# Causal mask of the rope attention added by VectorE instead of by TensorE products; probability copies on ScalarE; another order within a head pair

**Profiler page.** How to read it: one execution, slowest core, us unless ns; L and a number is a source line. 1 busy time by engine, 2 the same in 40 slices (tenths; PEclk the granted TensorE clock), 3 DMA queues, 4 the chain that set the end, 5 groups by cost and what they waited for, 6 DMA issues and landing times.

```text
span 1516.9 us, 27018 instructions
## 1 busy us (share of the span) xinstructions
PE 1366.9 (90%) x10138; PEld 1053.2 (69%) x10138; DVE 934.9 (62%) x2299; ACT 772.3 (51%) x2000; POOL 374.8 (25%) x402
## 2 busy tenths in 40 slices
PE   5998999899989997789999999999899999899974
PEld 4777778686868686567766766767667677667652
DVE  3346353635544564789677777776685786686633
ACT  3342433324241421477667476677576676676731
POOL 1113122203121320423222312332232232223000
PEclk8799999999999999799999999999999999999995
DMA  6510000000000000201101101111011011001000
GB/s 182 81 49 29 1 1 2 0 1 1 1 1 1 1 2 0 84 29 57 43 36 43 50 35 40 39 63 50 15 57 43 29 57 57 29 36 49 16 0 14
DMA packets 38480, 50.20 MB, mean 33 GB/s; under 512 B 7696, under 2 KB 19792, under 8 KB 37968
## 3 DMA queue, kind: packets, MB, share of 16 engines
q1 hardware_dynamic: 36736, 47.16, 9.5%
q10 hardware_dynamic: 1616, 1.32, 0.3%
HBM read 10.70 MB, written 4.19 MB: 10 GB/s over the span
## 4 chain that ended last, share of the span: by engine, by line
PE 33%; DVE 13%; ACT 9%; issue 3%; POOL 2%; DMA 0%; SPq 0%; DVEq 0%; POOLq 0%; PEldq 0%
PE bank L1643 7%; PE bank L1595 6%; PE bank L1625 6%; ACT r_prob L1709 4%; DVE r_ntop L1819 4%; PE bank L1669 4%; PE bank L1578 3%; PE bank L1574 2%; DVE r_by_cos L1810 2%; ACT r_probT L1725 1%; DVE r_kT L1801 1%; ACT r_straight L1700 1%; POOL r_crossed L1756 1%; DVE r_xn L224 1%; ACT r_ctxT L1720 1%
## 5 line engine op out<-in xcount | busy, mean ns | idle before, releaser
L1709 ACT ACTIVATE r_prob<-bank,r_ntop 128x512 f32<-128x512 f32 (+3 forms) x512 | 264.4, 526 | 260.7 <-DVE r_ntop L1819 259.2
L1819 DVE TENSOR_REDUCE r_ntop<-bank 128x1 f32<-128x512 f32 (+3 forms) x512 | 220.5, 482 | 55.6 <-PE bank L1603 54.7
L1756 POOL TENSOR_TENSOR r_crossed<-r_crossed,rope_sb 128x512 f32<-128x512 f32 x128 | 174.6, 1367 | 215.3 <-DMA r_crossed<-r_straight 215.0
L1595 PE MATMUL bank<-r_kT,r_qT 64*128 64x256 f32 (+1 forms) x1536 | 196.0, 374 | 29.5 <-ACT r_prob L1709 29.4
L1625 PE MATMUL bank<-ident,r_prob 128*128 128x128 f32 x1280 | 188.5, 283 | 9.2 <-DVE r_probT L1839 5.6
L1595 PEld LDWEIGHTS bank<-r_kT,r_qT 64*128 64x128 f32 x1536 | 128.3, 191 | 68.9 <-issue 62.3
L1625 PEld LDWEIGHTS bank<-ident,r_prob 128*128 128x128 f32 x1280 | 143.0, 142 | 41.8 <-issue 17.6
L1643 PE MATMUL bank<-r_probT,r_vals 128*64 128x512 f32 (+3 forms) x1024 | 151.7, 438 | 0.0
L1180 ACT ACTIVATE prob<-shifted 128x392 f32<-128x392 f32 x64 | 34.5, 539 | 209.8 <-DVE shifted L1325 209.8
L1340 DVE COPY z<-bank 128x512 f32<-128x512 f32 x128 | 81.4, 678 | 96.5 <-PE bank L1009 96.5
L1256 POOL TENSOR_TENSOR prob<-prob,inv 128x392 f32<-128x392 f32 x64 | 54.4, 850 | 348.8 <-DVE inv L1332 348.8
(11 more groups left out here) (245 smaller groups left out, 2366.0 us busy)
## 6 DMA issues: line engine op xcount, KB each, us to landing
r_crossed<-r_straight SPq DMA_DIRECT2D x256, 128.0 KB, 2.0
wqkv_sb<-in_L_attn_a_w_qkv_dram SPq DMA_DIRECT2D x1, 1536.0 KB, 7.8
wide<-in_L_attn_b_wqkv_dram SPq DMA_DIRECT2D x3, 512.0 KB, 3.5
out_dram<-x SPq DMA_DIRECT2D x6, 256.0 KB, 2.8
unmixed<-cmat SPq DMA_DIRECT2D x8, 128.0 KB, 3.1
wide<-unmixed SPq DMA_DIRECT2D x1, 1024.0 KB, 4.9
mixed<-wide SPq DMA_DIRECT2D x1, 1024.0 KB, 4.5
cmat<-mixed SPq DMA_DIRECT2D x8, 128.0 KB, 6.0
```

The source lines that it names most:

```text
L1595: nc.tensor.matmul(dst[e][:, at + lo:at + hi], qT[rows[e], p, t * P:(t + 1) * P], kT[rows[e], p, lo:hi], start=(at + lo == 0), stop=False, ...
L1709: ins = nc.scalar.activation(prob[:, p % 2, e, OFF[t]:OFF[t] + w], SB[sring.slot((p, n, e))][:, at:at + w], ACT.Exp, bias=ntop[:, p % 2, e ...
L1756: nc.gpsimd.tensor_tensor(crossed[:, g % C, :], crossed[:, g % C, :], rope_sb[:, 1, :], ALU.mult)\
L1819: ins = nc.vector.tensor_reduce(ntop[:, p % 2, e, t:t + 1], SB[sring.slot((p, n, e))][:, at:at + w], AX_X, ALU.max, negate=True)
```

**Old kernel.**

- time, median of three runs: 1517.89 us (1517.88 to 1518.11)
- the profiled execution: 1518.67 us, of which the span of the trace is 1516.9 us
- busy over the span: PE 1366.9 us (90%), PEld 69%, DVE 934.9 us (62%), ACT 772.3 us (51%), POOL 25%
- busy from 1100 to 1200 us, in the rope stage: PE 94.13 us, PEld 69.26 us, DVE 74.56 us, ACT 68.82 us, POOL 29.74 us
- waits of PE's score products for ACT's exponentials, 700 to 1400 us: 20.1 us in 12 waits
- waits of DVE's row maxima for PE, 700 to 1400 us: 40.1 us in 58 waits
- waits of DVE's scaled context for PE, 700 to 1400 us: 68.4 us in 37 waits
- waits of DVE for the output projection, 700 to 1400 us: 41.3 us in 7 waits

**Computes.**

```python
qkv = jnp.einsum('bsh,hf->bsf', x, wqkv).reshape(b, s, 3, H, D)
q, k, v = (qkv[:, :, 0], qkv[:, :, 1], qkv[:, :, 2])
q = rope_alternate(q, pos)
k = rope_alternate(k, pos)
q = q / jnp.sqrt(jnp.float32(D)).astype(q.dtype)
logits = jnp.einsum('bqhd,bkhd->bhqk', q, k)
causal = jnp.where(jnp.tril(jnp.ones((s, s), dtype=bool))[None, None], 0.0, NEG_INF).astype(logits.dtype)
probs = jax.nn.softmax(logits + causal, axis=-1)
ctx = jnp.einsum('bhqk,bkhd->bqhd', probs, v).reshape(b, s, H * D)
return jnp.einsum('bsf,fh->bsh', ctx, wo)
```

**Patch.** The twelve bf16 products of a pair that add the causal block go. In their place VectorE adds a float32 mask to the diagonal blocks in PSUM ahead of the maxima of each head's group and waits on a semaphore of its own for that add. The copy of t3 goes from VectorE to ScalarE. In `STEP`, f0 and r go ahead of t0 and q0, and f1 ahead of q1. The bf16 mask and its preparation, a load and a copy at the start, go as well; a float32 mask of 128 x 128 is loaded straight into its tile.

```diff
-            T_ON_ACT = [True, True, True, False, True]
+            T_ON_ACT = [True, True, True, True, True]
...
-            STEP = ["x", "s0", "t0", "q0", "r", "f0", "s1", "t1", "t2", "q1", "f1", "v", "s2", "q2", "t3", "t4"]
+            STEP = ["x", "s0", "f0", "r", "t0", "q0", "s1", "t1", "t2", "f1", "q1", "v", "s2", "q2", "t3", "t4"]
...
                                 for e in range(2):
-                                    nc.tensor.matmul(dst[e][:, at + lo:at + hi], qT[rows[e], p, t * P:(t + 1) * P],
-                                                     kT[rows[e], p, lo:hi], start=(at + lo == 0), stop=False,
-                                                     skip_group_check=True)
+                                    ins = nc.tensor.matmul(dst[e][:, at + lo:at + hi], qT[rows[e], p, t * P:(t + 1) * P],
+                                                           kT[rows[e], p, lo:hi], start=(at + lo == 0), stop=True,
+                                                           skip_group_check=True)
+                                    if hi == w and t == SROWS[n][-1]:
+                                        sring.fill(ins, (p, n, e))
                             at += w
-                        last = SROWS[n][0] * P
-                        for a in range(2):
-                            for e in range(2):
-                                into = dst[e][:, last:at].rearrange("p (m k) -> p m k", k=P)[:, :, a * DH:P]
-                                ins = nc.tensor.matmul(into, causal16[rows[e], 0, a, :],
-                                                       over(causal16[rows[e], 1, a, a * DH:P], len(SROWS[n])),
-                                                       start=False, stop=(a == 1), skip_group_check=True)
-                                if a == 1:
-                                    sring.fill(ins, (p, n, e))
...
                     def maxima(b, p, n):
                         for e in range(2):
                             sring.wait_full(dve, (p, n, e), b)
+                            m = len(SROWS[n])
+                            lo = SROWS[n][0] * P
+                            own = SB[sring.slot((p, n, e))][:, lo:lo + m * P].rearrange("p (m k) -> p m k", k=P)
+                            nc.vector.tensor_tensor(own, own, over(causal_mask[:, :], m), ALU.add).then_inc(s_masked[n], 1)
+                            dve.wait_ge(s_masked[n], b * H + 2 * p + e + 1)
                             at = 0
```

More of the change, by code:

```diff
@@ L133, in hybrid_block @@
     c_rowmask = nc.inline_tensor(rowmask.reshape(P, -1), "c_rowmask").ap()
-    halves = np.zeros((P, 2, 2, P), np.float32)
-    for part in range(P):
-        for a in range(2):
[L137 to L140, removed]
+    c_causal = nc.inline_tensor(causal, "c_causal").ap()
     c_rope = nc.inline_tensor(rope.reshape(P, -1).astype(np.float32), "c_rope").ap()
@@ L155, in hybrid_block @@
         ident = keep("ident", [P, P])
-        causal16 = keep("causal16", [P, 2, 2, P], BF16)
+        causal_mask = keep("causal_mask", [P, P])
         power = keep("power", [P, 8])
@@ L752, in hybrid_block @@
                 fmask = tmp("fmask", [P, 2 * GROUP * 2 * KEYS])
-                fcausal = tmp("fcausal", [P, 4 * P])
                 s_w = sem("qkv_weights_loaded")
@@ L784, in _ @@
                         act.dma_start(fmask[:, :], c_rowmask).then_inc(s_const, 16)
-                        act.dma_start(fcausal[:, :], c_halves).then_inc(s_const, 16)
+                        act.dma_start(causal_mask[:, :], c_causal).then_inc(s_const, 16)
                         act.dma_start(bias_row[:, :], b_out.rearrange("(a d) -> a d", a=1).broadcast_to([P, D]))\
@@ L873, in _ @@
                         nc.vector.tensor_copy(pick16[:, :], fpick[:, :])
-                        nc.vector.tensor_copy(rowmask16[:, :, :].rearrange("p a k -> p (a k)"), fmask[:, :])
-                        nc.vector.tensor_copy(causal16[:, :, :, :].rearrange("p a b k -> p (a b k)"), fcausal[:, :])\
+                        nc.vector.tensor_copy(rowmask16[:, :, :].rearrange("p a k -> p (a k)"), fmask[:, :])\
                             .then_inc(s_cast, 1)
@@ L1453, in hybrid_block @@
             s_top = [sem(f"rope_top{n}") for n in range(NS)]
+            s_masked = [sem(f"rope_masked{n}") for n in range(NS)]
             s_inv = sem("rope_inv")
@@ L1594, in scores @@
                                 for e in range(2):
-                                    nc.tensor.matmul(dst[e][:, at + lo:at + hi], qT[rows[e], p, t * P:(t + 1) * P],
-                                                     kT[rows[e], p, lo:hi], start=(at + lo == 0), stop=False,
-                                                     skip_group_check=True)
-                            at += w
-                        last = SROWS[n][0] * P
-                        for a in range(2):
-                            for e in range(2):
-                                into = dst[e][:, last:at].rearrange("p (m k) -> p m k", k=P)[:, :, a * DH:P]
-                                ins = nc.tensor.matmul(into, causal16[rows[e], 0, a, :],
-                                                       over(causal16[rows[e], 1, a, a * DH:P], len(SROWS[n])),
-                                                       start=False, stop=(a == 1), skip_group_check=True)
-                                if a == 1:
-                                    sring.fill(ins, (p, n, e))
+                                    ins = nc.tensor.matmul(dst[e][:, at + lo:at + hi], qT[rows[e], p, t * P:(t + 1) * P],
[3 more added lines that the diff above has]
+                                        sring.fill(ins, (p, n, e))
+                            at += w
                     def prob_transpose(b, p, n):
```

**Predicted.** The prediction took TensorE to bound the rope stage, with the adds in a loop it waits on. Some +16 us less about 6 us saved made +10 us: 1528 us, between 1485 and 1556 us.

**After the run.** The kernel now needs 3.3% more time.

The changed kernel takes 1571.16 us, the median of three runs (1562.56 to 1571.16), against 1517.89 us: slower, with a ratio of 1.0332 (95% interval 1.0292 to 1.0373), some 50 us. The forecast was 1528 us and at most 1556.

A forecast was written before the change was run, and what follows sets the result against it.

The forecast's parts named there:

- TensorE is busy for 94% of the rope stage, and the causal products are 1.39 us a pair, 89 us at most: Rope stage: TensorE bounds the kernel, and removing the causal products can win at most 89 us over 64 pairs.
- Six adds are 1.99 us a pair, less 0.69 us for the copy: VectorE: six mask adds cost 1.99 us a pair, the dropped copy returns 0.69, so it gains 1.30 us plus unpriced waits.
- The added time sits in a loop of scores, maxima, exponentials, ScalarE's copies and q2, and makes a pair without feed-forward work 0.3 to 0.5 us longer: Pairs without feed-forward work: add and wait, about 0.45 us per head, delay q2 and the next s0 by 0.3 to 0.5 us.
- Pairs with feed-forward work have slack on TensorE and come out about even: Pairs with feed-forward phases: TensorE has slack but VectorE has extra work, so they come out about even.
- The sum: +16 us, less 6: Over 64 pairs: some +16 us, less about 6 us saved by shorter TensorE work where nothing waits, giving +10 us.
- ScalarE's extra copy is a cost, and the order hardly matters: ScalarE gets one more copy, about 0.6 us a pair, in a loop TensorE waits on; the new order hardly matters.
- The other side: the engines decouple, and a pair falls to 12.4 us: VectorE's 11.1 us plus 1.3 us of waits set a 12.4 us pair, total 1467 us; chance of faster 0.36.

**Why the prediction was wrong.**

The main cause of the slower kernel is the mask's adds on VectorE. With the adds alone, old copy and old order kept, the kernel took 1581.4 us (ratio 1.0414), and without any mask 1501.9 us (0.9906), so the adds cost 77 us (a difference of ratios of 5.1% of 1518 us, as all prices here are reckoned). What the change gives back for them is small: the products that went were worth 14 us, and the copy moved to ScalarE 16 us when the adds are there (1.0414 to 1.0308). That leaves about 47 us; the whole change was measured at 50, where 10 had been forecast.

The step that failed is the one that put the head pairs with feed-forward work at nothing; they make most of the loss. The steps one by one (s0, s1 and s2 are a pair's three groups of scores, q2 its last projection):

- *TensorE is busy for 94% of the rope stage, and the causal products are 1.39 us a pair, 89 us at most.* As a bound it holds, but it says nothing of the size. Without the products, and nothing in their place, the kernel got 14 us faster. They ran in a gap: behind the 64-row score products the load of 128-row weights waited 0.33 us when the causal products were gone, against 0.07 us behind them, and from the first product of s0 to the first transpose it was 1.06 instead of 1.15 us. The Trainium skill, in TensorEngine Tiling (Array Packing), section Key Properties, says that changing the tiling mode drains TensorE; the 0.33 us between 64-row and 128-row weights agree with that. The forecast did allow only 6 us for what the shorter TensorE work saves; measured were 14.
- *Six adds are 1.99 us a pair, less 0.69 us for the copy.* The adds came out as forecast, 291 and 425 ns against 287 and 421. Left out of the sum were the 34 ns that VectorE stands for each add to land and the maxima's longer busy time (239.4 against 220.5 us), together 32 us over the kernel or 0.5 us a pair. The forecast named them, as waits that no row prices, and then dropped them except in one group.
- *The added time sits in a loop of scores, maxima, exponentials, ScalarE's copies and q2, and makes a pair without feed-forward work 0.3 to 0.5 us longer.* The loop is there: TensorE's waits in the 15 steps from s0 to s0 without feed-forward work rose from 1 to 15 us, 6 us of the growth at projections that waited for ScalarE's copies. The size was met by luck: these steps grew by 0.51 us on average, but by anything from 0.03 to 1.60 us, and none by 0.3 to 0.5. Reductions of similar length behind the maxima, where no exponentials wait for them, cost 21 us for 106.5 us of VectorE's time, a fifth; the adds ahead of the maxima cost 77 us for 161 us, nearly half. So the larger part of the price is the place, by an estimate in proportion 45 of 77 us, and the rest is that VectorE comes late.
- *Pairs with feed-forward work have slack on TensorE and come out about even.* This is the step that failed. Their steps grew by 0.77 us each, more than the others, and make 37 of the 45 us that the steps lost. TensorE's waits in them rose from 42 to 90 us: those of score products for exponentials from 28 to 39 us, and most of the rest at transposes and projections that waited for ScalarE's copies. One turn shows how VectorE comes into it: the next s0 waited 0.75 us for the exponentials of s2, these for the maxima, and the maxima for an add that VectorE began 1.7 us after the scores had started. How much of the longer waits for copies comes in the same way, from exponentials that ScalarE does late, was not measured on its own.
- *The sum: +16 us, less 6.* The 16 us stand for the pairs without feed-forward work alone; at 0.3 to 0.5 us each they would be 32 pairs or more. The kernel has 16 such pairs of 64, not about half, and the 15 steps measured gave 7.6 us. That term was twice what was measured, and the one put at nothing was 37 us.
- *ScalarE's extra copy is a cost, and the order hardly matters.* The order alone gave a ratio of 0.9970 (0.9941 to 0.9999), so the second half holds. The first does not: the copy alone gave 0.9967 (0.9940 to 0.9994), and beside the adds it gave back 1.1%.
- *The other side: the engines decouple, and a pair falls to 12.4 us.* Nothing of that was seen. VectorE was busy for 550.8 of 700 us in the changed kernel's stage, well short of full, and still had the largest share of the chain that ended last, 24% of the span against 13% before. Here an engine that ScalarE and TensorE wait for in turn, through three score banks, slowed the loop at 79% busy.

What stays open: the split between place and time rests on reductions that read SBUF, have no wait of their own and took two thirds of the adds' time, and on scaling in proportion. That both count is shown; 32 and 45 us are an estimate.

**What to carry to other kernels.**

Price an instruction by the distance from the start of what stands before it to the start of what stands behind it, with and without it, and not by its busy time: the causal products showed 1.39 us a pair of busy time and 0.33 us of this distance, and were worth 0.2. Before work moves to an engine with idle time, look whether it lands between a producer and the step that frees a buffer; there nearly half of each microsecond came through to the total here, and behind that step a fifth. Slack of one engine in a stretch is no slack for a chain that runs over two others and comes back to it. And count the turns of a loop that a term stands for: 16 pairs were taken for half of 64.

**What the runs showed of the hardware.**

Four small bf16 products of 64 rows, behind float32 products of 64 rows and ahead of weights of 128 rows, cost 0.09 us at s0 here, since the load of the 128-row weights waits 0.33 us there without them. The Trainium skill's page Perfetto Trace Analysis, in Identifying the Most-Contended Engine, warns that matmul busy time is no good measure of how close a kernel is to its limit; here TensorE's busy share from 700 to 1400 us was 95% before and 94% without the mask's products (664.07 and 658.24 of 700 us). When the maxima had to wait for an add ahead of them on VectorE itself, the engine stood idle for 34 ns per add on average and lost overlap besides: 512 maxima took 239.4 us of busy time instead of 220.5.
